# Ternary weight quantization with magnitude and sign on ScalarE, 2048-column projection tiles, and paired attention buffers

## Chip, cores and metric

The kernel runs on 8 cores of one Trainium2 chip. Each core takes one of the 8 sequences of the batch and holds no data in common with the others: every core prepares all the weights for itself and then computes the layer for its own 2048 tokens. The metric is the device time of the slowest core, in microseconds (us).

## The reference

One transformer layer in which attention and a feed-forward block stand side by side on the same normalized input, for `x` of 8 x 2048 x 2048 in float32:

```python
xn = _layernorm(x, axis=-1)
x = x + _L0_attn_ref(xn, wq, wk, wv, wo, q_gamma, k_gamma) + _L0_ffn_ref(xn, w_gate_up, w_proj)
```

Attention has 16 query heads on 4 key/value heads of 128, a root-mean-square norm on queries and keys, scores capped as `50*tanh(s/50)`, a causal mask and a softmax. The feed-forward block first turns its two weight matrices (16384 x 2048 and 2048 x 8192) into ternary ones, in groups of 64 along a row:

```python
w = w_fp32.astype(jnp.bfloat16)
w_g = w.reshape(-1, g)
scale = jnp.clip(jnp.mean(jnp.abs(w_g), axis=-1, keepdims=True), 1e-08, None)
q = jnp.clip(jnp.round(w_g / scale), -1, 1)
w_hat = (q * scale).reshape(w.shape)
```

and then computes `silu(gate) * up`, a root-mean-square norm and the projection back to 2048.

## The kernel before

The program has two blocks, one after the other, with a full drain of all DMAs between them.

The first block prepares weights. `wclass` (L264) runs over tiles of 128 rows of one weight matrix. For each tile POOL issues a DMA that brings the rows in as bf16 (L272) into one of two buffers `wnat`; for the two quantized matrices `quant_steps` (L226) makes the ternary tile in one of two buffers `what`; TensorE transposes it, eight 128 x 128 blocks at a time, into the one PSUM buffer `pW` (L286); ScalarE copies the eight blocks out (L307); and SP stores them to DRAM. The matrices follow each other: `wk` and `wv` (4 tiles each, kept in SBUF), `wq` (16 tiles), `wgu` (128 tiles of 2048 columns, quantized), `wo` (16 tiles), `wp` (16 tiles of 8192 columns, quantized).

All of `quant_steps` is on VectorE. Seven wide or narrow steps follow each other: the sum of magnitudes per group (L237), four narrow steps that make the scale and the threshold `th_f` and its negative `nth_f` (L240 to L251), the two comparisons `w > th` (L255, into `u_t`) and `w < -th` (L256, into `v_t`), their difference (L258), and the product with the scale (L261, into `what`).

How the transposed tile leaves depends on the matrix. For `wq` and `wgu` (mode "panel") the two copies fill `pstage`, two buffers, and one store of 512 KB goes out per tile (L311). For `wo` and `wp` (mode "dsgroup") four tiles together fill `dstage`, of which there is one, and after every fourth tile SP issues one store of 128 KB per 128 columns (L319): 16 stores for a tile of 2048 columns, 64 for one of 8192.

The second block runs over four slices of 512 tokens. Each slice has a layer norm with transposes (four token tiles), the K, V and Q projections, attention (4 token tiles x 16 heads, L589 to L676), the output projection, the gate/up products (L727 to L771) and the down projection (L805). One head of attention is a chain over the engines: scores on PE (L600), tanh on ACT (L607), mask and row maximum on DVE (L612 to L627), exp on ACT (L632), row sum, reciprocal and normalization on DVE (L638 to L645), transposes on PE (L654), copies on ACT (L659), the product with V on PE (L667), and a copy on DVE (L674). Tanh output `TB`, exp output `PB`, normalized `PBn` and transposed `PTB` have one buffer each inside `big_sb`.

What sets the order: every step is written with `pp.add` (L62), which appends it to the queue of its engine. Each engine runs its queue in the order of the calls; `add` works out from `reads` and `writes` which semaphores a step waits for. A step that waits holds up everything behind it on its engine. Between engines only the data counts, so a step that is called later can run earlier on another engine. Two lines of `add` matter below: a DMA that writes a DRAM tensor which the previous store from the same queue also writes waits for that store,

```python
                    else:
                        if eng in self.COMPUTE:
                            continue
                waits[sm] = max(waits.get(sm, 0), pv)
```

because SP is not one of the `COMPUTE` engines; and the first copy into `dstage` of a new group waits until all stores that read the old group have landed.

## Time and profile before

| | |
|---|---|
| timed runs of before | 10673.23 and 11217.42 us, median 10945.33 us |
| profiled execution | 10669.38 us |
| its span (slowest core, core 3) | 10667.7 us |
| spans of the 8 cores | 10639.2 to 10667.7 us |
| first block, weights (core 3) | 0 to 2834.81 us |
| of it `wgu` / `wo` / `wp` | 1505.06 / 166.66 / 1002.37 us |
| busy on core 3: PE / DVE / ACT | 4930.6 / 3550.1 / 2076.0 us |

The span runs from the first to the last instruction of the slowest core; the execution's own time is 1.7 us longer. A row of the time-ordered view has its start, its length, the engine, the line, what it writes and reads, and in square brackets how long the engine sat idle before it and on what it waited. "What" and "idle before" are averages only in the grouped views. All times are microseconds unless marked ns.

### The profile page before, as it was taken

What the parts mean: (1) busy time and instruction counts of PE and PEld (TensorE: products, weight loads), DVE (VectorE), ACT (ScalarE), POOL (GpSimd) and SP (SyncE); (2) the same over time, 40 slices, a digit from 0 to 9 for tenths busy, and PEclk for the clock granted to TensorE, in tenths of its full rate; (3) what the DMA queues carried; (4) which work ended last, traced back from release to release, by engine and by line L of the source; (5) the groups of instructions that cost most, each with busy time, mean ns of one, the idle gap of its engine ahead of it and who ended that gap; (6) DMA issues with size and microseconds to landing.
All of it is one profiled execution on the core that took longest, in us unless ns stands there. A gap on an engine that the chain in (4) does not pass through costs nothing.

```text
span 10667.7 us, 72365 instructions; the slowest of 8 cores (10639.2 to 10667.7 us)
## 1 busy us (share of the span) xinstructions
PE 4930.6 (46%) x24416; PEld 2447.2 (23%) x24416; DVE 3550.1 (33%) x4823; ACT 2076.0 (19%) x3538; POOL 140.6 (1%) x268
## 2 busy tenths in 40 slices
PE   2111111111141688652278864233888543335878
PEld 1111111001120333221133322111333221112333
DVE  3999992966233100133210013222000232221000
ACT  2111111111112110013311001343110124442110
POOL 0000000000000000000000000000000000000000
PEclk9999999999975899875599986555999765557999
DMA  5333334322100233300033420000334200001334
GB/s 119 89 89 90 90 89 95 78 73 59 53 32 0 91 118 121 112 32 0 0 107 118 127 92 30 0 0 8 122 117 131 75 22 0 0 0 54 118 113 136
DMA packets 353865, 747.31 MB, mean 70 GB/s; under 512 B 26592, under 2 KB 231648, under 8 KB 349408
## 3 DMA queue, kind: packets, MB, share of 16 engines
q1 hardware_dynamic: 319584, 587.49, 17.0%
q0 software_dynamic: 33920, 155.21, 7.4%
q8 instruction: 203, 3.33, 0.1%
q14 instruction: 158, 1.29, 0.0%
HBM read 730.01 MB, written 134.22 MB: 81 GB/s over the span
## 4 chain that ended last, share of the span: by engine, by line
PE 41%; DVE 13%; ACT 13%; issue 5%; DMA 1%; DVEq 0%; ACTq 0%; POOLq 0%; POOL 0%
PE p_out L821 9%; PE pB L754 8%; PE pA L742 8%; ACT big_sb L632 4%; DVE mst_sb L620 3%; PE pA L509 3%; PE pT L654 3%; ACT big_sb L659 3%; ACT big_sb L607 3%; PE p_out L667 3%; PE p_out L701 2%; DVE rkb_sb L537 2%; DVE big_sb L760 2%; ACT hsq L764 2%; PE pA L600 1%
## 5 line engine op out<-in xcount | busy, mean ns | idle before, releaser
L286 PE MATMUL pW<-ident_sb,what 128*128 128x128 bf16 x3072 | 388.6, 306 | 2008.7 <-DVE what L261 1322.3
L654 PE MATMUL pT<-ident_sb,big_sb 128*128 128x128 bf16 x2176 | 293.0, 304 | 1762.5 <-DVE big_sb L645 1602.7
L821 PE MATMUL p_out<-wst,big_sb 128*128 128x512 bf16 x4096 | 921.2, 389 | 107.5 <-DVE outb L833 107.5
L754 PE MATMUL pB<-xnT_sb,wst 128*128 128x512 bf16 x4096 | 925.8, 379 | 0.0
L742 PE MATMUL pA<-xnT_sb,wst 128*128 128x512 bf16 x4096 | 925.3, 379 | 0.0
L760 DVE TENSOR_TENSOR big_sb<-As,pB 128x512 bf16<-128x512 f32 x256 | 176.2, 688 | 2098.7 <-PE pB L754 2098.7
L286 PEld LDWEIGHTS pW<-ident_sb,what 128*128 128x128 bf16 x3072 | 297.3, 138 | 2099.9 <-issue 2099.9
L654 PEld LDWEIGHTS pT<-ident_sb,big_sb 128*128 128x128 bf16 x2176 | 204.4, 134 | 1903.4 <-issue 1903.4
L821 PEld LDWEIGHTS p_out<-wst,big_sb 128*128 128x128 bf16 x4096 | 408.5, 100 | 619.0 <-issue 159.0
L307 ACT COPY pstage<-pW 128x1024 bf16<-128x1024 bf16 x288 | 291.5, 1012 | 1313.7 <-PE pW L286 1292.0
L632 ACT ACTIVATE big_sb<-big_sb,mst_sb 128x512 bf16<-128x512 f32 (+3 forms) x640 | 414.1, 648 | 640.0 <-DVE mst_sb L627 640.0
L237 DVE TENSOR_REDUCE gsum<-wnat 128x32 f32<-128x2048 bf16 (+1 forms) x144 | 430.6, 2990 | 316.1 <-DMA wnat<-wp 182.8
L754 PEld LDWEIGHTS pB<-xnT_sb,wst 128*128 128x128 bf16 x4096 | 400.8, 98 | 483.3
L261 DVE TENSOR_TENSOR what<-u_t,sc_bf 128x2048 bf16<-128x2048 bf16 (+1 forms) x144 | 432.5, 3003 | 217.5 <-PE pW L286 202.4
L742 PEld LDWEIGHTS pA<-xnT_sb,wst 128*128 128x128 bf16 x4096 | 398.6, 97 | 439.1 <-issue 0.2
L255 DVE TENSOR_TENSOR u_t<-wnat,th_f 128x2048 bf16<-128x2048 bf16 (+1 forms) x144 | 432.5, 3003 | 15.9 <-DVE nth_f L251 1.2
L256 DVE TENSOR_TENSOR v_t<-wnat,nth_f 128x2048 bf16<-128x2048 bf16 (+1 forms) x144 | 431.3, 2995 | 0.0
L659 ACT COPY big_sb<-pT 128x1024 bf16<-128x1024 bf16 (+7 forms) x384 | 293.1, 763 | 677.6 <-PE pT L654 677.6
L674 DVE CAST big_sb<-p_out 128x128 bf16<-128x128 f32 x256 | 74.7, 292 | 1017.3 <-PE p_out L667 978.3
L833 DVE SCALAR_TENSOR_TENSOR outb<-p_out,invc_sb,xs_sb 128x512 f32<-128x512 f32 x64 | 46.6, 749 | 1014.0 <-PE p_out L821 921.9
L667 PE MATMUL p_out<-big_sb,v_sb 128*128 128x128 bf16 x2176 | 272.8, 306 | 224.0 <-ACT big_sb L659 224.0
L620 DVE TENSOR_REDUCE mst_sb<-big_sb 128x1 f32<-128x512 f32 (+3 forms) x640 | 352.1, 600 | 27.5 <-DVE big_sb L612 1.7
(92 smaller groups left out, 4706.9 us busy)
## 6 DMA issues: line engine op xcount, KB each, us to landing
wst<-wguT_s SPq DMA_DIRECT2D x512, 512.0 KB, 3.3
wst<-wpT_s SPq DMA_DIRECT2D x256, 512.0 KB, 3.7
wnat<-wgu POOLq DMA_DIRECT2D x128, 512.0 KB, 5.2
wguT_s<-pstage SPq DMA_DIRECT2D x128, 512.0 KB, 2.6
wnat<-wp POOLq DMA_DIRECT2D x16, 2048.0 KB, 14.5
wpT_s<-dstage SPq DMA_DIRECT2D x256, 128.0 KB, 1.7
wst<-wqT_s SPq DMA_DIRECT2D x64, 512.0 KB, 3.3
wst<-woT_s SPq DMA_DIRECT2D x64, 512.0 KB, 3.8
```

What stands on the lines that cost most here:

```text
L255: e.tensor_tensor(u3, w3, thb, ALU.is_gt)
L256: return e.tensor_tensor(v3, w3, nthb, ALU.is_lt)
L261: pp.add("vector", lambda e: e.tensor_tensor(h3, u3, scb, ALU.mult), reads=["ut", "scbf"], writes=[WH])
L286: ins = e.transpose(pW[:, b * 128:(b + 1) * 128], srcT[:, blk * 128:(blk + 1) * 128], ident_sb[:])
L620: ins = e.reduce_max(mst_sb[:, j:j + 1], TB[:, j * 512:j * 512 + nj], AX.X)
L632: pp.add("scalar", (lambda j=j, nj=nj: lambda e: e.activation(PB[:, j * 512:j * 512 + nj], TB[:, j * 512:j * 512 + nj], AF.Exp, bias=mst_s ...
L654: ins = e.transpose(pT[:, b * 128:(b + 1) * 128], PBn[:, c * 128:(c + 1) * 128], ident_sb[:])
L659: pp.add("scalar", (lambda r=r, n=n: lambda e: e.copy(PTB[:, r * 1024:r * 1024 + n * 128], pT[:, 0:n * 128]))(), reads=["pT"], writes=["PTB"])
L667: ins = e.matmul(pO[h % 2], v_sb[:, c * 512 + g * 128: c * 512 + (g + 1) * 128], PTB[:, c * 128:(c + 1) * 128], start=(c == 0), stop=(c == ...
L742: ins = e.matmul(pA[:], wst_sb[wr1][:, dc * 128:(dc + 1) * 128], xnT_sb[:, dc * 512:(dc + 1) * 512], start=(dc == 0), stop=(dc == DC - 1))
L754: ins = e.matmul(pB[:], wst_sb[wr2][:, dc * 128:(dc + 1) * 128], xnT_sb[:, dc * 512:(dc + 1) * 512], start=(dc == 0), stop=(dc == DC - 1))
L821: ins = e.matmul(p_out[:, t * 512:(t + 1) * 512], big_sb[:, hc * 512 + t * 128: hc * 512 + (t + 1) * 128], wst_sb[wr][:, (hc % 4) * 512:(h ...
```

## The change

Three edits are made together.

1. Quantization. Two ScalarE passes per tile are added at the head of `quant_steps`: the magnitude of the tile into `aw_t` and its sign into `sg_t`, one buffer each. On VectorE the second comparison and the negative threshold go; `|w| > th` takes the place of `w > th`, and its product with the sign takes the place of the difference.
2. Tiles of the projection weights. `wp` is now read as 64 tiles of 128 x 2048, four column blocks of 2048 per group of 512 rows, instead of 16 of 128 x 8192. `wnat`, `what`, `u_t` and `dstage` shrink to a quarter. A group of four tiles is stored with 16 stores.
3. Attention and layer norm. `TB`, `PB`, `PTB` and the small statistics get two sets that alternate from head to head; `PBn` goes, as the normalization is done in place. In the layer norm the squares and the normalized tile share the alternating `TB`.

```diff
-            wnat = [wsb("wnat0", [128, 8192], BF16), wsb("wnat1", [128, 8192], BF16)]
...
+            wnat = [wsb("wnat0", [128, 2048], BF16), wsb("wnat1", [128, 2048], BF16)]
...
+            sg_t = wsb("sg_t", [128, 2048], BF16)
+            aw_t = wsb("aw_t", [128, 2048], BF16)
...
-            dstage = wsb("dstage", [128, 64 * 512], BF16)
+            dstage = wsb("dstage", [128, 16 * 512], BF16)
...
+                pp.add("scalar", (lambda sl=sl, wcols=wcols: lambda e: e.activation(
+                    aw_t[:, 0:wcols], wnat[sl][:, 0:wcols], AF.Abs))(),
+                    reads=[WN], writes=["awt"])
+                pp.add("scalar", (lambda sl=sl, wcols=wcols: lambda e: e.activation(
+                    sg_t[:, 0:wcols], wnat[sl][:, 0:wcols], AF.Sign))(),
+                    reads=[WN], writes=["sgt"])
                 pp.add("vector", lambda e: e.tensor_reduce(
                     gsum[:, 0:G], w3, AX.X, ALU.add, apply_absolute_value=True),
                     reads=[WN], writes=["gsum"])
...
-                def cmps(e):
-                    e.tensor_tensor(u3, w3, thb, ALU.is_gt)
-                    return e.tensor_tensor(v3, w3, nthb, ALU.is_lt)
-                pp.add("vector", cmps, reads=[WN, "thf"], writes=["ut", "vt"])
-                pp.add("vector", lambda e: e.tensor_tensor(u3, u3, v3,
-                                                           ALU.subtract),
-                       reads=["ut", "vt"], writes=["ut"])
...
+                pp.add("vector", lambda e: e.tensor_tensor(u3, a3, thb, ALU.is_gt),
+                       reads=["awt", "thf"], writes=["ut"])
+                pp.add("vector", lambda e: e.tensor_tensor(u3, u3, s3, ALU.mult),
+                       reads=["ut", "sgt"], writes=["ut"])
                 pp.add("vector", lambda e: e.tensor_tensor(h3, u3, scb, ALU.mult),
                        reads=["ut", "scbf"], writes=[WH])
...
-            wclass(wp_d, 16, 8192, True, "dsgroup", dst=wpT_s, dstres="wpTs")
+            def wp_src(i):
+                g, cc, ii = i // 16, (i // 4) % 4, i % 4
+                row = (g * 4 + ii) * 128
+                return wp_d[row:row + 128, cc * 2048:(cc + 1) * 2048]
...
+            wclass(None, 64, 2048, True, "dsgroup", dst=wpT_s, dstres="wpTs",
+                   srcfn=wp_src, wrowfn=wp_row)
...
-        TB = big_sb[:, 8192:12288].bitcast(F32)
-        PB = big_sb[:, 12288:14336]
-        PBn = big_sb[:, 14336:16384]
-        PTB = big_sb[:, 16384:18432]
-        OT_sb = big_sb[:, 18432:26624]
+        OT_sb = big_sb[:, 8192:16384]
+        TBp = [big_sb[:, 16384:20480].bitcast(F32),
+               big_sb[:, 24576:28672].bitcast(F32)]
+        PBp = [big_sb[:, 20480:22528], big_sb[:, 28672:30720]]
+        PTBp = [big_sb[:, 22528:24576], big_sb[:, 30720:32768]]
...
+                    par = (t * HQ + h) % 2
+                    TB = TBp[par]
+                    PB = PBp[par]
+                    PTB = PTBp[par]
+                    mo = 16 * par
```

Place 1 is the queue of ACT in the `wgu` stage; `pstage0` and `pstage1` are the two store buffers of the tile, `sem_tensor` counts steps of PE, `sem_vector` of DVE, `sem_g_ws` stores, `sem_g_wnat` loads. Before, two tiles:

```order
L307 COPY pstage1<-pW 128x1024 [waits sem_g_ws1,sem_tensor]
L307 COPY pstage1<-pW 128x1024 [waits sem_tensor]
L307 COPY pstage0<-pW 128x1024 [waits sem_g_ws0,sem_tensor]
L307 COPY pstage0<-pW 128x1024 [waits sem_tensor]
L307 COPY pstage1<-pW 128x1024 [waits sem_g_ws1,sem_tensor]
```

And the same place now:

```order
L241 ACTIVATE sg_t<-wnat0 128x2048 [waits sem_vector]
L313 COPY pstage0<-pW 128x1024 [waits sem_g_ws0,sem_tensor]
L313 COPY pstage0<-pW 128x1024 [waits sem_tensor]
L238 ACTIVATE aw_t<-wnat1 128x2048 [waits sem_g_wnat1,sem_vector]
L241 ACTIVATE sg_t<-wnat1 128x2048 [waits sem_vector]
L313 COPY pstage1<-pW 128x1024 [waits sem_g_ws1,sem_tensor]
L313 COPY pstage1<-pW 128x1024 [waits sem_tensor]
```

The magnitude and the sign of a tile stand behind both copies of the tile before it.

Place 2 is SP's queue in the `wp` stage; `sem_scalar` counts steps of ACT, `sem_g_wpTs` the landed stores of this matrix. Before, two groups of four tiles:

```order
L319 DMA wpT_s<-dstage 128x512 [waits sem_scalar]
L319 DMA wpT_s<-dstage 128x512 [waits sem_g_wpTs] x63
L319 DMA wpT_s<-dstage 128x512 [waits sem_g_wpTs,sem_scalar]
L319 DMA wpT_s<-dstage 128x512 [waits sem_g_wpTs] x63
L319 DMA wpT_s<-dstage 128x512 [waits sem_g_wpTs,sem_scalar]
```

And now:

```order
L326 DMA wpT_s<-dstage 128x512 [waits sem_scalar]
L326 DMA wpT_s<-dstage 128x512 [waits sem_g_wpTs] x15
L326 DMA wpT_s<-dstage 128x512 [waits sem_g_wpTs,sem_scalar]
L326 DMA wpT_s<-dstage 128x512 [waits sem_g_wpTs] x15
L326 DMA wpT_s<-dstage 128x512 [waits sem_g_wpTs,sem_scalar]
```

The same 256 stores of the same size stand in 16 groups instead of four, and each still waits for the one before it.

Place 3 is PE's queue in attention, two heads of a token tile with 16 key blocks; `pA` and `pB` are the score buffers, `pT` holds the transposed probabilities, `p_out` the product with V. Before:

```order
L600 MATMUL pB<-knT_sb,big_sb 128x512 [waits sem_scalar]
L654 MATMUL pT<-ident_sb,big_sb 128x128 [waits sem_vector]
L654 MATMUL pT<-ident_sb,big_sb 128x128 x7
L654 MATMUL pT<-ident_sb,big_sb 128x128 [waits sem_scalar]
L654 MATMUL pT<-ident_sb,big_sb 128x128 x7
L667 MATMUL p_out<-big_sb,v_sb 128x128 [waits sem_scalar]
L667 MATMUL p_out<-big_sb,v_sb 128x128 x15
L600 MATMUL pA<-knT_sb,big_sb 128x512
```

And now:

```order
L624 MATMUL pB<-knT_sb,big_sb 128x512 [waits sem_scalar]
L683 MATMUL pT<-ident_sb,big_sb 128x128 [waits sem_scalar,sem_vector]
L683 MATMUL pT<-ident_sb,big_sb 128x128 x7
L683 MATMUL pT<-ident_sb,big_sb 128x128 [waits sem_scalar]
L683 MATMUL pT<-ident_sb,big_sb 128x128 x7
L697 MATMUL p_out<-big_sb,v_sb 128x128 [waits sem_scalar]
L697 MATMUL p_out<-big_sb,v_sb 128x128 x15
L624 MATMUL pA<-knT_sb,big_sb 128x512
```

Nothing moved here: the scores of a head still stand behind the product with V of the head before it, and only one wait gained a second semaphore.

## Rows read from the trace of the kernel before

**Rows 1.** Head of the profile's page.
```profile
span 10667.7 us, 72365 instructions; the slowest of 8 cores (10639.2 to 10667.7 us)
```
**Rows 2.** Windows (`wgu`, `wo`, `wp`): length, busy us by engine, PEclk, DMA share, GB/s.
```profile
153.90:1658.96 1505.06, 257.02 (x2032) 196.73 (x2032) 1407.35 (x1279) 257.05 (x254) 67.53 (x128) 1.00 0.37 90
1665.78:1832.44 166.66, 32.38 (x256) 24.79 (x256) 0.00 (x0) 32.38 (x32) 8.44 (x16) 1.00 0.40 88
1832.44:2834.81 1002.37, 129.53 (x1024) 99.05 (x1024) 640.41 (x160) 129.54 (x129) 7.39 (x14) 1.00 0.28 69
```
**Rows 3.** Timeline of `wgu`: first tile's L261, one steady tile, last tile's L261.
```profile
163.60 2.29 DVE L261 TENSOR_TENSOR what<-u_t,sc_bf 128x2048 bf16<-128x2048 bf16 x1
...
705.03 2.29 DVE L261 TENSOR_TENSOR what<-u_t,sc_bf 128x2048 bf16<-128x2048 bf16 x1
707.24 2.28 DVE L237 TENSOR_REDUCE gsum<-wnat 128x32 f32<-128x2048 bf16 x1
...
707.47 1.01 PE L286 MATMUL pW<-ident_sb,what 128*128 128x128 bf16 x8 [8.48 <-DVE what L261]
708.58 1.01 ACT L307 COPY pstage<-pW 128x1024 bf16<-128x1024 bf16 x1 [8.47 <-PE pW L286]
...
710.58 0.17 DVE L251 TENSOR_SCALAR nth_f<-sc_f 128x32 f32<-128x32 f32 x1
...
710.84 1.01 ACT L307 COPY pstage<-pW 128x1024 bf16<-128x1024 bf16 x1 [1.25 <-PE pW L286]
710.86 2.29 DVE L255 TENSOR_TENSOR u_t<-wnat,th_f 128x2048 bf16<-128x2048 bf16 x1
713.06 2.28 DVE L256 TENSOR_TENSOR v_t<-wnat,nth_f 128x2048 bf16<-128x2048 bf16 x1
715.45 1.23 DVE L258 TENSOR_TENSOR u_t<-u_t,v_t 128x2048 bf16<-128x2048 bf16 x1
...
716.78 2.29 DVE L261 TENSOR_TENSOR what<-u_t,sc_bf 128x2048 bf16<-128x2048 bf16 x1
...
1658.96 2.29 DVE L261 TENSOR_TENSOR what<-u_t,sc_bf 128x2048 bf16<-128x2048 bf16 x1
```
**Rows 4.** ACT: two line groups by shape (busy, mean ns), then two timeline rows.
```profile
L413 ACT ACTIVATE big_sb<-xs_sb 128x2048 f32<-128x2048 f32 x16 | 30.6, 1912 | 841.2 <-DMA xs_sb<-x 841.2
L764 ACT ACTIVATE hsq<-big_sb 128x512 bf16<-128x512 bf16 x256 | 161.1, 629 | 929.3 <-DVE big_sb L760 929.3
...
2855.57 1.01 ACT L450 COPY xnT_sb<-pT 128x1024 bf16<-128x1024 bf16 x1 [1.25 <-PE pT L444]
2856.48 1.91 ACT L413 ACTIVATE big_sb<-xs_sb 128x2048 f32<-128x2048 f32 x1
```
**Rows 5.** Timeline of `wo`, ACT, where one group of `dstage` ends and the next begins.
```profile
1683.32 1.01 ACT L307 COPY dstage<-pW 128x1024 bf16<-128x1024 bf16 x1 [1.25 <-PE pW L286]
...
1716.59 1.01 ACT L307 COPY dstage<-pW 128x1024 bf16<-128x1024 bf16 x1 [32.25 <-DMA woT_s<-dstage]
```
**Rows 6.** Timeline of `wp`: ACT and DVE behind the first 64 stores; the last 64.
```profile
2182.03 1.01 ACT L307 COPY dstage<-pW 128x1024 bf16<-128x1024 bf16 x1 [156.46 <-DMA wpT_s<-dstage]
...
2197.94 8.69 DVE L261 TENSOR_TENSOR what<-u_t,sc_bf 128x8192 bf16<-128x8192 bf16 x1 [76.98 <-PE pW L286]
...
2717.15 115.25 SPq L319 DMA_DIRECT2D wpT_s<-dstage  x64
```
**Rows 7.** Attention: a wait of PE (total, times, longest), then one timeline place.
```profile
PE pT L654 <- DVE big_sb L645: 1602.7, 256, 9.2
...
9011.00 1.65 PE L667 MATMUL p_out<-big_sb,v_sb 128*128 128x128 bf16 x14 [1.03 <-ACT big_sb L659]
9012.45 0.63 PE L600 MATMUL pA<-knT_sb,big_sb 128*128 128x512 bf16 x1
```
**Rows 8.** Table loads of ACT at one line, from the line groups.
```profile
L607 ACT ACT_TABLE_LOAD x4 | 5.1, 1283 | 21.0 <-DVE rqc_sb L552 15.7 <-PE pB L600 5.3
```
**Rows 9.** DMA issues by line: count, size, median us from issue to landing.
```profile
wnat<-wgu POOLq DMA_DIRECT2D x128, 512.0 KB, 5.2
```

More of the change, by code:

```diff
@@ L271, in wclass @@
                     PS = f"pstage{sl}"
-                    pp.add("gpsimd", (lambda i=i, sl=sl: lambda e: e.dma_start(
-                        out=wnat[sl][:, 0:wcols],
-                        in_=src[i * 128:(i + 1) * 128, :]))(), writes=[WN],
+                    if srcfn is None:
+                        sfn = (lambda i=i: lambda: src[i * 128:(i + 1) * 128, :])()
+                    else:
+                        sfn = (lambda i=i: lambda: srcfn(i))()
+                    pp.add("gpsimd", (lambda sfn=sfn, sl=sl, wcols=wcols:
+                                      lambda e: e.dma_start(
+                        out=wnat[sl][:, 0:wcols], in_=sfn()))(), writes=[WN],
                         group=f"g_{WN}")
@@ L630, in build @@
+                    pp.add("vector", (lambda J=J, mo=mo: lambda e: e.reduce_max(
+                        mst_sb[:, mo + 4:mo + 5], mst_sb[:, mo:mo + J], AX.X))(),
+                        reads=[RMS], writes=[RMS])
+                    pp.add("vector", (lambda mo=mo: lambda e: e.tensor_scalar_mul(
+                        mst_sb[:, mo + 5:mo + 6], mst_sb[:, mo + 4:mo + 5],
+                        -CAP))(),
+                        reads=[RMS], writes=[RMS])
                     for j in range(J):
@@ L638, in build @@
[L638 to L644 removed]
+                            AF.Exp, bias=mst_sb[:, mo + 5:mo + 6], scale=CAP,
@@ new lines, in build @@
+                            accum_out=mst_sb[:, mo + 8 + j:mo + 9 + j]))(),
+                            reads=[RTB, RMS], writes=[RPB, RMSS])
+                    pp.add("vector", (lambda J=J, mo=mo: lambda e: e.reduce_sum(
+                        mst_sb[:, mo + 12:mo + 13], mst_sb[:, mo + 8:mo + 8 + J],
+                        AX.X))(),
+                        reads=[RMSS], writes=[RMSS2])
+                    pp.add("vector", (lambda mo=mo: lambda e: e.reciprocal(
+                        mst_sb[:, mo + 13:mo + 14], mst_sb[:, mo + 12:mo + 13]))(),
+                        reads=[RMSS2], writes=[RMSS2])
@@ L672, in pv @@
                         return ins
-                    pp.add("tensor", pv, reads=["PTB"] + vres, writes=[PO])
+                    pp.add("tensor", pv, reads=[RPTB] + vres, writes=[PO])
                     pp.add("vector", (lambda h=h, t=t: lambda e: e.tensor_copy(
```

121 lines of the change are left out of this document (58 added, 63 removed).

## The prediction

> **What bounds the kernel now.** I read the head of the page first: one core's span is 10667.7 us and the profiled execution took 10669.38 [rows 1]. The sum below is made against that execution. It agrees with the lower of the two timed runs, 10673.23; the median, 10945.33, is the middle of two runs that lie 5% apart and is no base for a sum of durations.
>
> Second, the windows of the weight stages. They are one after the other and nothing of the second block runs beside them, so whatever they gain or lose reaches the end. In the 1505 us of `wgu` DVE is busy for 1407, ACT and PE for 257 each: DVE bounds that stage. In `wp` DVE is busy for only 640 of 1002 us, so something else bounds part of it [rows 2].
>
> Third, the timeline of one `wgu` tile. From one L261 to the next it is 11.75 us, all DVE [rows 3]. PE and ACT work in its shadow: the transposes start 2.44 us after L261, the first copy at 3.55, the second copy runs from 5.81 to 6.82; then ACT waits 8.47 us for the next tile. From the first tile's L261 (163.60) to the last's (1658.96) there are 127 periods, a mean of 11.775 us; the 0.025 over the steady tile is small irregularities, and I add 0.03 for them below.
>
> Fourth, the places where `dstage` changes hands. In `wo` the last copy of a group ends at 1684.33 and the next starts at 1716.59: 16 stores of 128 KB, each waiting for the one before it, hold ACT for 32.25 us, 2.0 us per store [rows 5]. In `wp` 64 stores hold ACT for 156.46 us (2.44 each); DVE works two tiles ahead meanwhile and loses only 76.98. The last 64 are issued in 115.25 us, 1.80 each [rows 6].
>
> Fifth, attention. PE waits 1602.7 us in all for the normalized probabilities, 256 times, once per head. The scores of the next head start right behind the product with V of the head before it, in PE's order [rows 7].
>
> **Edit 1, the quantization.** On DVE one comparison goes (713.06 less 710.86, 2.20 us) and one narrow step, L251 at 710.58, of which no more than its 0.17 us can be saved; as such steps overlap I take 0.10. The comparison that stays, the product with the sign (in place of the difference, same shapes and types) and the product with the scale I take at the durations of the rows they replace. DVE alone would then need 2.21 (L261 to L237) + 3.52 (L237 to the comparison) + 2.39 + 1.33 = 9.45 us per tile [rows 3].
>
> But the order rows of ACT put the magnitude of tile i+1 behind both copies of tile i, and these copies wait for tile i to be quantized and transposed. So the shadow becomes part of a ring: L261 of tile i, transposes, copy, transposes, copy, magnitude of i+1, comparison, product with the sign, L261 of i+1. Only `aw_t`'s place in ACT's queue does this; the data of tile i+1 was there long before. The ring, from rows:
>
> - L261 to the end of the second copy: 6.82 us [rows 3]; the next pass starts 0.10 before a copy ends, as the square at 2856.48 does behind the copy that ends at 2856.58: 6.72 [rows 4].
> - The magnitude pass over 128 x 2048: the trace has none. The nearest row, a square of the same size from float32, takes 1.91 us. Below, it cannot undercut the 512-column pass from bf16, 0.63; above, four of those give 2.52 [rows 4]. I take 1.91, the row of equal size: 8.63.
> - Hand-over to DVE, 0.10 as from PE to ACT in rows 3: 8.73, when the comparison starts. DVE has been ready since 5.73, so it idles for 3.0 us.
> - Comparison to product 2.39, product to L261 1.33 [rows 3]: 12.45. The sign pass starts at 8.53 and ends by 10.44, before the product at 11.12 asks for it; its cover is the comparison.
>
> With 0.03 added a tile takes 12.48 us, where it took 11.775. The first tile still gains 2.3, as ACT is free when it arrives: its L261 comes at 161.3. The last comes at 161.3 + 127 x 12.48 = 1746.3 instead of 1658.96: **+87 us** for `wgu`. `wo` is not quantized and stays at 166.66 [rows 2]. The loads keep their cover: a buffer is now freed by the sign pass instead of L256, and its load, 5.2 us from issue to landing [rows 9], is not asked for until a whole period later.
>
> **Edit 2, `wp` in 64 tiles.** The number, size and chain of the 256 stores stay, but `dstage` now changes hands 16 times. Of a group of four tiles, the first is quantized while the 16 stores of the group before it run; its copy starts when they have landed. Its second copy is done 3.27 us later (708.58 to 711.85, rows 3), and only then comes the next magnitude pass, which waits in the queue behind the held copies. So DVE can no longer work two tiles ahead, and three ring periods follow: 32.3 + 3.27 + 3 x 12.48 = 73.0 us per group. Sixteen groups are 1168; the last 16 stores, with nothing beside them, cost 16 x 1.80 [rows 6] plus 2.5 to the next block's start (2834.81 less the end of the last issue at 2832.40): 31. Together 1199, against 1002.37 before [rows 2]: **+197 us**. For the stores inside, 1.80 and 2.44 each are the ends from rows 6; I take the 2.0 of rows 5, the same 16 stores with one load of the same size beside them.
>
> **Edit 3, attention and layer norm: 0.** The alternating buffers free ACT's tanh and DVE's writes from readers of the head before. But no wait of that kind ends last: tanh waits for the scores, and these stand behind the product with V in PE's queue, unchanged in the order rows, so the heads cannot overlap. Bounds: a gain of 1602.7 if the waits of rows 7 were all filled, a loss of some 0.1 us for an extra wait in each of 256 heads, 26. I take 0. In the layer norm the square of the next token tile already follows the copy at once [rows 4], and still stands behind it.
>
> **Sum.** 10669.4 + 87 + 197 = 10953.4, say **10954 us**, 2.7% above before. With stores at 31.5 to 34 us per group and the pass 0.03 either way, the forecast's own range is 10925 to 11000.
>
> **Rivals.**
>
> *Heads overlap (faster).* The two buffer sets are what such an overlap needs. From the point where a head's scores stand ahead of the previous head's transposes on PE, up to 1602.7 us of waiting could be filled: 10954 - 1603 = 9351. Against it: the order rows show PE's queue unmoved. Chance 0.03.
>
> *The passes are hidden (faster).* If the magnitude of tile i+1 reached DVE before it had its threshold, 5.73 us after L261, DVE's 9.45 would decide. `wgu` then takes 127 x (11.775 - 9.45) = 295 less, 297 with the first tile. In a `wp` group two tiles would be ready when the stores land, and it would take about 51 us: 16 x 51 + 31 = 847, 155 less. Together 10217. For it: ACT idles 8.47 us per tile. Against it: that idle time lies ahead of the copies in its queue. Chance 0.03.
>
> *Slower, but within 2%.* Stores inside the groups at 1.80 us make 28.8 instead of 32.3: 56 us less, 10898. With a pass 0.09 shorter on the 175 tiles in a ring (127 + 48) it is 10882. For it: the rate of the last 64 stores. Against it: those had no loads beside them, and these have one per group. Chance 0.12.
>
> *Dearer stores.* At the 2.44 of the first 64, 39.1 per group: 109 more, 11063. For it: the loads of all eight cores still run in this stage. Against it: those 64 had four times the load size beside them. Chance 0.07.
>
> *Tables.* Copies and squares follow tanh in this kernel without a load of their own, and a load takes 1.28 us [rows 8]; no row shows magnitude or sign. If the sign needs another table, its pass ends at 11.72 in the ring, 0.8 too late: 175 x 0.8 = 140 more, 11094. If the magnitude needs a reload as well, 1.28 more in each: 11318. The Trainium skill (ScalarE: Activation LUTs, on table sets) says that cheap functions, abs among them, are in every set, and names sign only in a list of accuracies; by that rule at most one load is added in all. It agrees with the missing loads at copies and squares here. Chance 0.06.
>
> **How the numbers follow.** The forecast has the rest, 0.69. Faster by over 2% (about what a measurement of this kernel can tell from no change): 0.03 + 0.03 = 0.06. Within 2%: 0.12. Slower: 0.69 + 0.07 + 0.06 = 0.82. The range reaches below the third rival, to 10860, and above the dearer stores and the first price of the tables, to 11110; what is left out is the two faster ones and the dearest table case.
>
> **What would show it right or wrong.** In the profile after: the step that takes L261's place every 12.4 to 12.5 us in `wgu`, with DVE idle some 3.0 us before each comparison and released by ACT; the magnitude pass at 1.9 us starting as the second copy ends; 15 waits of ACT for the stores of `wpT_s`, each some 28.7 us (32.3 less the 3.6 of the two passes ahead of the held copy); the next block starting near 3119 instead of 2834.81; attention's heads as long as before, and PE's wait before the transposes still near 1600. A period near 9.5, table loads in the weight block, or a first block under 2900 us would make the prediction wrong.

## The result, and the profile after

The changed kernel is slower: its ratio to the kernel before is 1.0307, with a 95% interval from 1.0277 to 1.0338. The prediction said 1.0267 (10954 against 10669.4), with a range up to 11110 us. The lowest times of the changed kernel lie between 10983 and 10999 us, those of the kernel before, in all the comparisons, between 10666 and 10681. The plain median over the eleven timed runs of the changed kernel, 11184.95, lies above the predicted range: in 7 of the 11 the cores of one die, once of both, show a lower granted clock (0.78 to 0.82 instead of 0.83), and the ratio leaves these runs out.

The head of the page after, the counterpart of [rows 1]; the profiled execution took 10998.94 us:

```profile
span 10997.4 us, 74897 instructions; the slowest of 8 cores (10963.3 to 10997.4 us)
```

The windows of core 3, the core whose rows stand ahead of the prediction: first the second block, then `wgu` from its first to its last product with the scale, then `wp`. The columns are those of [rows 2].

```profile
core 3: us, PE busy (x) PEld busy (x) DVE busy (x) ACT busy (x) POOL busy (x), PEclk, DMA share, GB/s
3133.26:10963.40 7830.14, 4458.97 (x20704) 2086.17 (x20704) 1499.78 (x3380) 1605.26 (x3073) 43.09 (x80) 0.76 0.20 65
159.95:1752.58 1592.63, 256.97 (x2032) 196.47 (x2032) 1107.94 (x1017) 715.13 (x508) 67.01 (x127) 1.00 0.36 84
1927.11:3133.26 1206.15, 129.50 (x1024) 99.03 (x1024) 558.42 (x512) 360.50 (x256) 32.71 (x62) 1.00 0.26 57
```

The reader is to see two things. DVE has less to do and its stage is longer: 1107.94 us busy in `wgu` instead of 1407, while the stage ends 93.6 us later (1752.58 against the 1658.96 of [rows 3]). And `wp` takes 1206.15 instead of 1002.37. With 1.0 from `wo`, the first block ends 298.4 us later (3133.26 against 2834.81), and the second block of this core is as long as before (7830.14; before, 10667.7 less 2834.81 is 7832.9). The end of the first block differs from core to core, in the kernel before from 2813.4 to 2834.8, and core 3 is the last there. On average over the eight cores it moves from 2824.5 to 3131.6, by 307.1 us.

One `wgu` tile of core 7, in order of time, as [rows 3] show one of before. L244 is the sum of magnitudes, L258 the comparison, L260 the product with the sign, L262 the product with the scale (in L261's place), L238 and L241 the magnitude and sign passes, L313 the copies:

```profile
696.01 2.29 DVE L262 TENSOR_TENSOR what<-u_t,sc_bf 128x2048 bf16<-128x2048 bf16 x1
...
698.45 1.01 PE L292 MATMUL pW<-ident_sb,what 128*128 128x128 bf16 x8 [9.24 <-DVE what L262]
699.56 1.01 ACT L313 COPY pstage<-pW 128x1024 bf16<-128x1024 bf16 x1 [5.64 <-PE pW L292]
...
701.46 0.18 DVE L255 TENSOR_SCALAR th_f<-sc_f 128x32 f32<-128x32 f32 x1
701.82 1.01 ACT L313 COPY pstage<-pW 128x1024 bf16<-128x1024 bf16 x1 [1.25 <-PE pW L292]
702.73 1.92 ACT L238 ACTIVATE aw_t<-wnat 128x2048 bf16<-128x2048 bf16 x1
...
704.54 1.90 ACT L241 ACTIVATE sg_t<-wnat 128x2048 bf16<-128x2048 bf16 x1
704.81 2.29 DVE L258 TENSOR_TENSOR u_t<-aw_t,th_f 128x2048 bf16<-128x2048 bf16 x1 [3.17 <-ACT aw_t L238]
...
707.21 1.23 DVE L260 TENSOR_TENSOR u_t<-u_t,sg_t 128x2048 bf16<-128x2048 bf16 x1
708.54 2.29 DVE L262 TENSOR_TENSOR what<-u_t,sc_bf 128x2048 bf16<-128x2048 bf16 x1
```

From L262 to L262 it is 12.53 us. DVE has its threshold at 701.64 and stands still for 3.17 us until ACT has made the magnitude. ACT made it late because the pass stands behind the copy of 701.82, which is work on the tile before. In before, the wait of 8.47 us on ACT lay in front of the copies; now 5.64 of it is still there, in the same place, and cannot be used.

One hand-over of `dstage` in `wp`, core 3, the counterpart of [rows 5] and [rows 6]:

```profile
2078.78 1.01 ACT L313 COPY dstage<-pW 128x1024 bf16<-128x1024 bf16 x1 [1.25 <-PE pW L292]
2079.69 1.91 ACT L238 ACTIVATE aw_t<-wnat 128x2048 bf16<-128x2048 bf16 x1
2079.87 31.37 SPq L326 DMA_DIRECT2D wpT_s<-dstage  x16
2081.50 1.90 ACT L241 ACTIVATE sg_t<-wnat 128x2048 bf16<-128x2048 bf16 x1
...
2085.50 2.29 DVE L262 TENSOR_TENSOR what<-u_t,sc_bf 128x2048 bf16<-128x2048 bf16 x1
...
2112.77 1.01 ACT L313 COPY dstage<-pW 128x1024 bf16<-128x1024 bf16 x1 [29.38 <-DMA wpT_s<-dstage]
...
2115.03 1.01 ACT L313 COPY dstage<-pW 128x1024 bf16<-128x1024 bf16 x1 [1.25 <-PE pW L292]
2115.94 1.91 ACT L238 ACTIVATE aw_t<-wnat 128x2048 bf16<-128x2048 bf16 x1
2117.75 1.90 ACT L241 ACTIVATE sg_t<-wnat 128x2048 bf16<-128x2048 bf16 x1
2118.02 2.29 DVE L258 TENSOR_TENSOR u_t<-aw_t,th_f 128x2048 bf16<-128x2048 bf16 x1 [26.54 <-ACT aw_t L238]
```

The tile whose last product starts at 2085.50 waits for ACT, ACT waits for the 16 stores until 2112.77, and DVE waits 26.54 us for a magnitude that is queued behind the held copies. It works one tile ahead and no further.

Four groups of the page after (busy us, mean ns of one, idle before, releaser):

```profile
L683 PE MATMUL pT<-ident_sb,big_sb 128*128 128x128 bf16 x2176 | 292.9, 304 | 1760.5 <-DVE big_sb L673 1600.7
...
L258 DVE TENSOR_TENSOR u_t<-aw_t,th_f 128x2048 bf16<-128x2048 bf16 x192 | 440.1, 2292 | 973.7 <-ACT aw_t L238 973.4
...
L313 ACT COPY dstage<-pW 128x1024 bf16<-128x1024 bf16 x160 | 161.9, 1012 | 949.2 <-DMA wpT_s<-dstage 430.7
...
L238 ACT ACTIVATE aw_t<-wnat 128x2048 bf16<-128x2048 bf16 x192 | 367.4, 1914 | 0.3 <-DMA wnat<-wp 0.3
```

These groups are those of core 7. DVE loses 973.4 us to the magnitude pass. The magnitude pass itself waits only 0.3 us for anything: it is late by its place in the queue alone. The 430.7 us are the 15 holds inside `wp`. In attention PE waits 1600.7 us for the normalized probabilities, where it waited 1602.7 [rows 7].

### The profile page after: what moved, and what is told of

Same layout as the page of the kernel before. It is cut to its first block, busy times and chain, and to the rows that moved or that the text cites. A ratio compares the mean times of both kernels' runs of the same rounds, so it can differ in the third digit from the quotient of the medians.

```text
span 10997.4 us, 74897 instructions; the slowest of 8 cores (10963.3 to 10997.4 us)
## 1 busy us (share of the span) xinstructions
PE 4953.3 (45%) x24416; PEld 2450.9 (22%) x24416; DVE 3174.0 (29%) x4919; ACT 2769.9 (25%) x3922; POOL 165.9 (2%) x316
## 4 chain that ended last, share of the span: by engine, by line
PE 40%; DVE 13%; ACT 12%; issue 5%; DMA 1%; DVEq 0%; ACTq 0%; POOLq 0%; POOL 0%
PE p_out L851 9%; PE pB L784 8%; PE pA L772 8%; ACT big_sb L659 4%; DVE mst_sb L645 3%; PE pA L526 3%; PE pT L683 3%; ACT big_sb L689 3%; ACT big_sb L631 3%; PE p_out L697 2%; PE p_out L731 2%; DVE rkb_sb L554 2%; DVE big_sb L790 2%; ACT hsq L794 1%; PE pA L624 1%
## 5 line engine op out<-in xcount | busy, mean ns | idle before, releaser
L683 PE MATMUL pT<-ident_sb,big_sb 128*128 128x128 bf16 x2176 | 292.9, 304 | 1760.5 <-DVE big_sb L673 1600.7
L851 PE MATMUL p_out<-wst,big_sb 128*128 128x512 bf16 x4096 | 940.5, 395 | 116.2 <-DVE outb L863 116.2
L258 DVE TENSOR_TENSOR u_t<-aw_t,th_f 128x2048 bf16<-128x2048 bf16 x192 | 440.1, 2292 | 973.7 <-ACT aw_t L238 973.4
L313 ACT COPY pstage<-pW 128x1024 bf16<-128x1024 bf16 x288 | 291.5, 1012 | 942.5 <-PE pW L292 929.5
L244 DVE TENSOR_REDUCE gsum<-wnat 128x32 f32<-128x2048 bf16 x192 | 437.5, 2279 | 299.3 <-DMA wnat<-wp 171.3
L262 DVE TENSOR_TENSOR what<-u_t,sc_bf 128x2048 bf16<-128x2048 bf16 x192 | 440.1, 2292 | 20.3 <-DVE u_t L260 0.5
L778 ACT ACTIVATE As<-pA 128x512 f32<-128x512 f32 x256 | 153.2, 598 | 1027.4 <-PE pA L772 1027.3
L313 ACT COPY dstage<-pW 128x1024 bf16<-128x1024 bf16 x160 | 161.9, 1012 | 949.2 <-DMA wpT_s<-dstage 430.7
L794 ACT ACTIVATE hsq<-big_sb 128x512 bf16<-128x512 bf16 x256 | 161.3, 630 | 929.6 <-DVE big_sb L790 929.6
L238 ACT ACTIVATE aw_t<-wnat 128x2048 bf16<-128x2048 bf16 x192 | 367.4, 1914 | 0.3 <-DMA wnat<-wp 0.3
```

The costliest lines, as they stand in the source:

```text
L244: pp.add("vector", lambda e: e.tensor_reduce(gsum[:, 0:G], w3, AX.X, ALU.add, apply_absolute_value=True), reads=[WN], writes=["gsum"])
L258: pp.add("vector", lambda e: e.tensor_tensor(u3, a3, thb, ALU.is_gt), reads=["awt", "thf"], writes=["ut"])
L262: pp.add("vector", lambda e: e.tensor_tensor(h3, u3, scb, ALU.mult), reads=["ut", "scbf"], writes=[WH])
L313: pp.add("scalar", (lambda dfn=dfn, n=n: lambda e: e.copy(dfn(), pW[:, 0:n * 128]))(), reads=["pW"], writes=[wres])
L683: ins = e.transpose(pT[:, b * 128:(b + 1) * 128], PB[:, c * 128:(c + 1) * 128], ident_sb[:])
L851: ins = e.matmul(p_out[:, t * 512:(t + 1) * 512], big_sb[:, hc * 512 + t * 128: hc * 512 + (t + 1) * 128], wst_sb[wr][:, (hc % 4) * 512:(h ...
```

## The experiments

The theory was that of the prediction: the magnitude's place in ACT's queue makes a ring, the ring costs 0.7 us per tile in `wgu`, and in `wp` it also takes away the tiles that DVE worked ahead during the stores. The rivals were that the sign pass or its tables cost the time, that the smaller tiles of `wp` cost it by themselves, or that the attention edit does.

### One edit at a time

**Edit 1 alone**: the kernel before with the two passes for all tiles of 2048 columns, and the old steps for those of 8192.

```diff
-                        quant_steps(wcols, sl)
+                        (quant_act if wcols == 2048 else quant_steps)(wcols, sl)
```

> Edit 1 alone: wgu is quantized with the magnitude and sign passes of ACT, wp keeps 16 tiles of 8192 columns and its comparisons on DVE, attention is as before. Theory of the ring (the next tile's magnitude waits in ACT's queue behind this tile's copies): the wgu tile takes 12.52 us as in the changed kernel, wp its 1002 us as before, so 127 x (12.52 - 11.775) less 2.3 = 92 us more than before, 10672 + 92 = 10764. Rival (a DVE pass fewer is a gain wherever the tile is DVE's): 9.45 us per tile, 297 us less, 10375. Rival (the extra time came from the second block): no change in the first block, 10672.

The lowest times are 10771 to 10778 us, some 1% above the lowest of before (10666 to 10674); the ratio, which takes in runs of before up to 10752, is 1.0058 with an interval from 1.0024 to 1.0092. On core 3 the first square of the second block starts at 2941.36 instead of 2844.64, +96.7. From its first to its last product with the scale (168.88 to 1761.49) `wgu` takes 1592.61 us, as long as in the changed kernel and 97.25 longer than before (1495.36): 127 periods, each 0.77 longer, where 0.705 was forecast. The rival that expected 297 us less fell, and so did the one that put the loss into the second block.

**Edit 2 alone**: the kernel before with `wp` in 64 tiles and the old quantization.

```diff
-            dstage = wsb("dstage", [128, 64 * 512], BF16)
+            dstage = wsb("dstage", [128, 16 * 512], BF16)
...
-            wclass(wp_d, 16, 8192, True, "dsgroup", dst=wpT_s, dstres="wpTs")
+            wclass(None, 64, 2048, True, "dsgroup", dst=wpT_s, dstres="wpTs",
+                   srcfn=wp_src, wrowfn=wp_row)
```

> Edit 2 alone: wp in 64 tiles of 2048 columns, all of the quantization on DVE, attention as before. Theory (in the changed kernel the loss of wp comes from the ring, which lets DVE do only one tile while 16 stores hold ACT): with the comparisons on DVE two tiles are ready when the stores land, a group of four takes 32.7 + 20.9 = 53.6 us, wp 16 x 53.6 + 31 = 889 instead of 1002, so 10672 - 113 = 10559, faster than before. Rival (16 hand-overs of dstage instead of 4 are the loss, whatever the engine): about 73 us per group, wp near 1199, 10870.

The two lowest times are 10643.6 and 10644.0 us, 22 to 30 under the lowest of before (10666 to 10674). The ratio, 0.9903 with an interval from 0.9874 to 0.9932, says more than that, because it takes in runs of before up to 10752; by itself it would be no verdict on a difference this small. The first block decides: it ends between 2785.8 and 2806.7 on the eight cores, where it ended between 2813.4 and 2834.8 before, 28.4 us earlier on average. The sign was right and the size was not. On core 3 the first square starts at 2808.51, 36 us earlier, and a group of four tiles takes 58.1 us on average. In order of time on core 3, the loads that POOL issues during one hold and the copy that ends it; then the summary of the 16 stores of that hold:

```profile
2130.32 0.53 POOL L278 DMA_DIRECT2D wnat<-wp  x1 [11.22 <-DVE v_t L256]
2142.07 0.53 POOL L278 DMA_DIRECT2D wnat<-wp  x1 [11.22 <-DVE v_t L256]
2153.81 0.53 POOL L278 DMA_DIRECT2D wnat<-wp  x1 [11.22 <-DVE v_t L256]
...
2164.73 1.01 ACT L312 COPY dstage<-pW 128x1024 bf16<-128x1024 bf16 x1 [38.45 <-DMA wpT_s<-dstage]
```

```profile
L325 SPq DMA_DIRECT2D wpT_s<-dstage x16: 319/320/320, 2126.4 to 2162.9; - x16
...
DMA to landing us min/median/max: 1.7/1.7/5.5
```

DVE works two tiles ahead here, so three loads are issued during one hold instead of one, and one store behind each of them is late: the store issues around the first load stand at 2126.36, 2128.16, 2130.24, 2132.51 and only then 2138.11. The slowest landing is 5.5 us where most take 1.7. The same summary for the hold of the changed kernel shown above, with one load beside it, is this:

```profile
L326 SPq DMA_DIRECT2D wpT_s<-dstage x16: 319/320/320, 2079.9 to 2110.9; - x16
...
DMA to landing us min/median/max: 1.7/1.8/4.3
```

This holds for the whole stage. Of the 256 stores of `wp` on core 3, 44 take over 3 us with edit 2 alone (3.3 to 5.5) and 15 in the changed kernel (4.0 to 5.5), one per hold; each of them was issued within 3.5 us behind a load. What the holds cost ACT on core 3 (total, times, longest), first with edit 2 alone, then in the changed kernel, where 3.61 us of the two passes lie ahead of each wait:

```profile
ACT dstage L312 <- DMA wpT_s<-dstage: 558.8, 15, 39.1
```

```profile
ACT dstage L313 <- DMA wpT_s<-dstage: 428.7, 15, 30.0
```

**Edit 3 alone**: the kernel before with the alternating buffers.

```diff
+        TBp = [big_sb[:, 16384:20480].bitcast(F32),
+               big_sb[:, 24576:28672].bitcast(F32)]
+        PBp = [big_sb[:, 20480:22528], big_sb[:, 28672:30720]]
+        PTBp = [big_sb[:, 22528:24576], big_sb[:, 30720:32768]]
```

> Edit 3 alone: weights prepared as before, attention and layer norm with two buffer sets and the normalization in place. Theory: no change, 10672 within 15 us, PE's wait before the transposes of probabilities near 1600 us as before. Rival (the buffers let heads overlap): over 300 us less. Rival (they add some 30 us, which would be the part of the measured loss that the forecast lacks): 10702.

The ratio is 1.0009 with an interval from 0.9954 to 1.0065, and PE's wait for the normalized probabilities adds up to 1604.3 us. The edit alone changes nothing that can be measured.

On core 3 the edits alone move the first square by +96.7, -36.1 and -13.2 (2831.49 with edit 3). The last number is a warning: edit 3 leaves the first block as it was, so a single core of a single execution is good to some 13 us. On average over the eight cores the end of the first block moves by +97.2, -28.4 and +1.0, together +69.8; all three at once move it by +307.1. So some 237 us belong to edits 1 and 2 together. A group of four takes 58.1 us with edit 2 alone and 73.0 in the changed kernel; sixteen times the difference is 238. That is the lost work ahead.

### The sign pass

**Without the sign pass.**

```diff
-                pp.add("scalar", (lambda sl=sl, wcols=wcols: lambda e: e.activation(
-                    sg_t[:, 0:wcols], wnat[sl][:, 0:wcols], AF.Sign))(),
-                    reads=[WN], writes=["sgt"])
...
-                pp.add("vector", lambda e: e.tensor_tensor(u3, u3, s3, ALU.mult),
-                       reads=["ut", "sgt"], writes=["ut"])
+                pp.add("vector", lambda e: e.tensor_tensor(u3, u3, a3, ALU.mult),
+                       reads=["ut", "awt"], writes=["ut"])
```

> The changed kernel without the sign pass on ACT; the product on DVE stays, with the magnitude in place of the sign, so the sign of the weights is left out. Theory: the sign pass lies beside the comparison and costs nothing, so the wgu tile stays at 12.52 us and the first block at about 3130 us. Rival (ACT is short of time): 1.8 us less per tile on 175 tiles, 317 us less.

One execution took 10987.72 us, and the first square of core 3 starts at 3144.33, against 3144.49 with the sign pass. DVE still waits 3.17 us per tile for the magnitude. In this place the sign pass, 1.90 us of ACT in each of 192 tiles, costs nothing.

**The sign ahead of the magnitude**, the two calls exchanged:

```diff
                 pp.add("scalar", (lambda sl=sl, wcols=wcols: lambda e: e.activation(
-                    aw_t[:, 0:wcols], wnat[sl][:, 0:wcols], AF.Abs))(),
-                    reads=[WN], writes=["awt"])
-                pp.add("scalar", (lambda sl=sl, wcols=wcols: lambda e: e.activation(
                     sg_t[:, 0:wcols], wnat[sl][:, 0:wcols], AF.Sign))(),
                     reads=[WN], writes=["sgt"])
+                pp.add("scalar", (lambda sl=sl, wcols=wcols: lambda e: e.activation(
+                    aw_t[:, 0:wcols], wnat[sl][:, 0:wcols], AF.Abs))(),
+                    reads=[WN], writes=["awt"])
```

> The changed kernel with the two ACT passes swapped, sign before magnitude. Theory: the magnitude is on the ring and the sign is not, so swapping puts one more pass of 1.81 us on it: a wgu tile of 14.3 us, 127 + 48 tiles, 317 us more in the first block, near 3447 instead of 3130. Rival (DVE or the stores set the period): no change.

The timeline of `wgu` in that kernel (L238 is now the sign, L241 the magnitude; slowest core):

```profile
704.26 1.91 ACT L238 ACTIVATE sg_t<-wnat 128x2048 bf16<-128x2048 bf16 x1
...
706.08 1.90 ACT L241 ACTIVATE aw_t<-wnat 128x2048 bf16<-128x2048 bf16 x1
708.15 2.29 DVE L258 TENSOR_TENSOR u_t<-aw_t,th_f 128x2048 bf16<-128x2048 bf16 x1 [4.79 <-ACT aw_t L241]
...
711.87 2.29 DVE L262 TENSOR_TENSOR what<-u_t,sc_bf 128x2048 bf16<-128x2048 bf16 x1
```

The period is 14.32 us (this L262 and the one before it, at 697.55), longer by 1.79 than with the magnitude first, which is one pass less its overlap. The first square of core 3 starts at 3467.16, +322.7. The same instructions, two of them exchanged on one engine, cost 323 us: the price is in the queue, not in the work.

### Undoing the order, the single buffer, and both

**The passes of the next tile ahead of this tile's copies**, with two buffers for each result. `load(i)` issues the tile's DMA and then its two passes:

```diff
+                if quant:
+                    load(0)
                 for i in range(ntiles):
...
+                        if i + 1 < ntiles:
+                            load(i + 1)
                         quant_steps(wcols, sl)
```

> The changed kernel with the magnitude and sign of tile i+1 put in ACT's queue ahead of the copies of tile i, two buffers each. Theory: the ring opens and DVE's own 9.45 us per tile decides: wgu 127 x (12.52 - 9.48) = 386 us less, and in wp two tiles are ready when the stores land, 57.5 instead of 73.5 us per group, 256 less; the first block ends near 2490 instead of 3130. Rival (the tile is bound by ACT's work or by the loads): the period stays above 12.

The timeline of `wgu` on core 3 (L260 comparison, L262 product with the sign, L264 with the scale, L228 and L231 the passes, L322 the copies):

```profile
706.18 2.29 DVE L264 TENSOR_TENSOR what<-u_t,sc_bf 128x2048 bf16<-128x2048 bf16 x1
...
711.63 0.18 DVE L257 TENSOR_SCALAR th_f<-sc_f 128x32 f32<-128x32 f32 x1
711.91 2.29 DVE L260 TENSOR_TENSOR u_t<-aw_t,th_f 128x2048 bf16<-128x2048 bf16 x1
711.98 1.01 ACT L322 COPY pstage<-pW 128x1024 bf16<-128x1024 bf16 x1 [1.25 <-PE pW L301]
712.89 1.91 ACT L228 ACTIVATE aw_t<-wnat 128x2048 bf16<-128x2048 bf16 x1
...
714.31 1.23 DVE L262 TENSOR_TENSOR u_t<-u_t,sg_t 128x2048 bf16<-128x2048 bf16 x1
714.70 1.90 ACT L231 ACTIVATE sg_t<-wnat 128x2048 bf16<-128x2048 bf16 x1
715.64 2.29 DVE L264 TENSOR_TENSOR what<-u_t,sc_bf 128x2048 bf16<-128x2048 bf16 x1
```

The period is 9.46 us, the sum of DVE's own steps that the prediction gave as 9.45, and in `wgu` DVE no longer waits for ACT. The passes have the same length as in the changed kernel; they now serve a tile further on. The first block of core 3 ends at 2518.2, 615 us earlier than in the changed kernel, where 642 was expected: `wgu` gave its 388, `wp` less than its 256, as a group takes 59 us there instead of 57.5 and DVE still waits once per group for a magnitude behind held copies (344.8 us in 16 waits). The execution took 10471.19 us: faster than both kernels.

**Two buffers `dstage`**, the ring left as it is:

```diff
-            dstage = wsb("dstage", [128, 16 * 512], BF16)
+            dstage = [wsb("dstage0", [128, 16 * 512], BF16),
+                      wsb("dstage1", [128, 16 * 512], BF16)]
```

with `dstage[(i // 4) % 2]` in the copies and the stores.

> The changed kernel with two dstage buffers that alternate from group to group; passes, tiles and stores as they are. Theory: the copies no longer wait for the 16 stores of the group before, 32.7 us of stores lie beside 4 x 12.52 = 50.1 us of ring, and a wp group takes 50.1 instead of 73.5: 16 x 23.4 = 374 us less, and some 60 less in wo, where stores then follow each other without a gap; the first block ends near 2690 instead of 3130. Rival (the stores themselves bound wp): no change, as their number and chain stay.

No copy waits for a store of `wp` any more, and a tile of that stage takes 12.52 us, the ring. The first block of core 3 ends at 2733.5, 400 us earlier, and some 40 us behind the expected end. Most of what is missing was a miscount: sixteen groups were given the saving, but `wp` has only fifteen holds inside, and its last stores lie bare as before. From the first `wp` copy to the block's end it is 822.5 us instead of 1168.5, 346 less where 374 was expected. The stores of `wo` gave 54 instead of 60: that matrix is not quantized, its copies follow each other quickly, its 64 stores are issued in 165.16 us, 2.58 each, and ACT still waits for them three times (the third time with the first copy of `wp`), 73.5 us in all on core 3, instead of four times and 131.0.

**Both**, two buffers and the passes ahead, the two diffs above put together:

> The passes one tile ahead and two dstage buffers together, stores still chained. Theory: a wgu tile takes 9.5 us; in wp a load beside a chained store costs 2.7 us on top of 1.87 per store, so 16 stores and 4 loads take 40.7 us, more than DVE's 4 x 9.48 = 37.9, and the stores bound a group at 41: first block near 2210. Rival (loads cost the stores nothing): 37.9 per group, DVE has no gaps, first block near 2165.

The first block ends at 2198.7 and the execution took 10051.43 us. Now the stores bound `wp`: 636.68 us for 256 of them, 2.49 each, 39.8 per group, where DVE would need 4 x 9.46 = 37.8. The waits of core 3 (total, times, longest) show what is left:

```profile
ACT dstage L323 <- DMA wpT_s<-dstage: 171.8, 14, 14.7
...
ACT dstage L323 <- DMA woT_s<-dstage: 82.1, 4, 25.3
```

**One store of 2 MB per group** in place of 16 of 128 KB, in the changed kernel:

```diff
-                        for hb in range(nb):
...
-                                in_=dstage[:, hb * 512:(hb + 1) * 512]))(),
...
+                            out=dst[row * 128:(row + nb) * 128, :].rearrange(
+                                "(b p) c -> p b c", p=128),
+                            in_=d[:].rearrange("p (b c) -> p b c", c=512)))(),
```

> The changed kernel with one store of 2 MB per group of four tiles in place of 16 chained ones of 128 KB; one dstage buffer. Theory (what holds ACT is 16 times the latency of a small store, not the bytes): a store of 512 KB lands in 2.6 us, so one of 2 MB should in 3 to 10 us, at most the 9.3 us that lie between a group's last copy and the next copy anyway; a wp group falls from 73.5 to 50 to 52 us, wo loses most of its three waits of 32 us, and the first block ends near 2700 instead of 3130. Rival (the bytes take the 32 us): no change.

The DMA issues of core 3 (count, size, median us from issue to landing) and one place of the timeline:

```profile
wpT_s<-dstage SPq DMA_DIRECT2D x16, 2048.0 KB, 9.2
...
woT_s<-dstage SPq DMA_DIRECT2D x4, 2048.0 KB, 14.2
```

```profile
2048.01 1.01 ACT L313 COPY dstage<-pW 128x1024 bf16<-128x1024 bf16 x1 [8.88 <-DMA wpT_s<-dstage]
```

The hold shrinks from some 29 us to at most 9.1: ACT waits for these stores ten times, 68.9 us in all, instead of fifteen times and 428.7, and the second block of core 3 starts at 2702.90, 430 us earlier. So the length of the hold is the chain, 16 stores each waiting for the one before it, and not the bytes. The execution's 10721.26 us understate this: its second block took 7963.1 us on core 3, 133 more than in the changed kernel, and the edit has no instruction there.

### What the alternating buffers need

**The next head's scores ahead of this head's transposes**, in the changed kernel: the steps of each head are recorded in three parts (scores to row maximum, exp to normalization, transposes to the copy after V) and written in another order.

```diff
+            play(0)
+            for k in range(nh):
+                play(3 * k + 1)
+                if k + 1 < nh:
+                    play(3 * k + 3)
+                play(3 * k + 2)
```

> The changed kernel with attention's queues rewritten: the scores, tanh and maximum of head h+1 are called between the normalization and the transposes of head h. Same buffers, same instructions. Theory: the two buffer sets pay once PE's order lets them; a head with 14 key blocks falls from 16.3 us to some 10, attention loses about 1000 us of its 2870, PE's wait before the transposes falls from 1600 below 700; the time is near 9980. Rival (the chain of a head is bound by DVE or ACT work, not by the order): less than 200 us gained.

The transposes' group on core 3 and the window of the second block:

```profile
L692 PE MATMUL pT<-ident_sb,big_sb 128*128 128x128 bf16 x2176 | 292.7, 303 | 334.9 <-ACT big_sb L698 160.2 <-DVE big_sb L681 149.4 <-ACT big_sb L638 23.5
```

```profile
3132.00:9596.00 6464.00, 4455.62 (x20704) 2089.57 (x20704) 1493.69 (x3380) 1581.02 (x3073) 43.11 (x80) 0.81 0.25 78
```

The wait for the normalized probabilities falls from 1600.8 us to 149.4 on this core, and the second block from 7830 to 6464. PE is busy for 4455.62 us there, as in the changed kernel (4458.97), so the gain is made of waits. The one execution took 9603.14 us, 1396 less than the profiled one of the changed kernel; I had expected some 1000. The new order with the two buffer sets is worth 13% of the time; the two sets with edit 3's order are worth nothing. Whether the order needs the second sets was not run: in it the exp of the next head still stands behind this head's transposes, so one set might have done as well.

### All together

**Passes ahead, two buffers and the head order**, the three diffs put together:

> Passes one tile ahead, two dstage buffers and the rewritten order of heads together. Theory: the first block gives 925 us as without the heads, attention 1395 as with the heads alone, and the two do not touch: 10983 - 925 - 1395 = 8663. Rival (the heads' gain depends on the state of the first block): off by over 100 us.

The lowest time is 8672.93 us, 10 above the expected 8663, so the gains of the two blocks do add up; the ratio to the kernel before is 0.8131, with an interval from 0.8096 to 0.8166.

**The same with one store per group**, the diff of that store on top:

> The same with one store of 2 MB per group. Theory: the stores no longer bound wp, a group takes DVE's 37.9 us, and wo loses its waits: some 100 us less than the version with chained stores, near 8560. Rival (a large store beside the loads slows these): no gain over the chained stores.

The lowest time is 8556.72 us, with the cores' spans from 8536 to 8555. In this kernel no copy waits for a store of `wp`, and the first square of core 3 starts at 2099.43 instead of 3144.49. It is the fastest of the kernels tried, some 20% under the kernel before (10666 beside it); no interval was worked out for it.

## Where the prediction was right, and the step that failed

**The step that failed: the base of the sum.** The prediction made its sum against one execution, 10669.38, and set the other timed run of before, 11217.42, aside as "no base for a sum of durations". It then put the spread between executions at nothing: neither the sum nor the range has a term for it. The eleven timed runs of the changed kernel lie between 10983.37 and 11475.31, and their median, 11184.95, is 75 us above the upper end of the range (11110) and 231 above the sum. The ten of before lie between 10670.62 and 11217.42, so the spread was there before the change; its cause stays open. Against the lowest times, the sum holds: 10983 to 10999 for 10954. What follows is about these.

**What bounds the kernel, and the sum of stages.** Right: on core 3 all of the difference arose in the first block, +298.4 us at its end, and -2.8 in the second block. The sum has +284 for the first block, which is too little: it is +298.4 on core 3 and +307.1 on average over the cores. The next two paragraphs name the terms. The forecast's own range, 10925 to 11000, is wider than the terms it is drawn from; 31.5 to 34 us per group and 0.03 per pass give 10935 to 10986.

**The ring (edit 1).** Right in mechanism, shown by three runs: with the passes ahead the period is 9.46 us, with the sign first 14.32, without the sign unchanged. The period was forecast at 12.48 and is 12.54 on core 3 (1752.58 less 159.95, over 127). The term at fault is the hand-over from ACT to DVE, taken as the 0.10 of PE to ACT: the pass ends at 704.65 and the comparison starts at 704.81, 0.16 to 0.17. The other terms came out as taken: 6.72 to the magnitude's start (702.73 less 696.01), a pass of 1.92, 2.40 and 1.33 on DVE. Over 127 periods that is 97 us on every core where 89.5 was forecast. The 2.3 us that the first tile was to gain can't be told: it comes at 159.95 on core 3 instead of 163.60, but between 156.9 and 163.6 on the cores of before and between 154.8 and 163.5 on those of the changed kernel. In all, `wgu` ends 93.6 us later on core 3 where 87 was forecast.

**`wp` in 64 tiles (edit 2).** Right in mechanism: 1206 us where 1199 was forecast. The 15 holds inside come to 428.7 us of ACT's waiting on core 3, 28.58 each where 28.7 was forecast; with the 3.61 of the two passes ahead of the held copy that is 32.2 per group against 32.3. A group takes 32.2 + 3.27 + 3 x 12.52 = 73.0. What I undersized is the first hold, of the last `wo` stores: the first `wp` copy starts at 1964.79, 37.7 after the end of the last `wo` copy at 1927.11. That is 5 of the 7 us missing; the longer period is most of the rest. The base was off as well: the 1002.37 of core 3 is the longest `wp` stage of the eight cores of before (984 to 1002, on average 992), so the stage grew by 214 us on average and not by 197.

The price of a store was right where it was used and wrong where I carried it on. The prediction took 2.0 us per store from a place with one load beside the 16 stores, and the ring lets one load run beside each hold. With edit 2 alone there are three, and ACT waits 37.3 us per hold (558.8 in 15) instead of 32.7, so edit 2 alone saved 28 us and not the expected 113.

**Attention and layer norm (edit 3): 0.** Right. Edit 3 alone makes no measurable difference, and the run with another order shows that the order of the queues was the reason, as read from the order rows.

**The rivals.** "Tables" fell: the passes are 1.91 and 1.90 us in 192 tiles, and the first block has one table load, as before:

```profile
L313 ACT ACT_TABLE_LOAD x1 | 1.3, 1283 | 22.3 <-PE pW L292 22.3
```

This agrees with the rule of the Trainium skill (ScalarE: Activation LUTs, on table sets) that was weighed there, and goes one step past it: the sign, which the page doesn't list among the cheap functions, needed no load of its own either. Two readings of that rival were loose. Its first price is 0.7 us per tile by its own numbers (11.72 + 0.10 less 11.12), not 0.8. And not every square and copy is without a load: in the kernel before, one of 1283 ns stands ahead of the first copy (L307) and one ahead of the first square (L413, at 2843.34), which [rows 8] don't show. "The passes are hidden" and "heads overlap" were real gains that this order of the queues gave away: 615 us in the first block for the one, 1366 us in the second block of core 3 for the other. "Dearer stores" (39.1 per group) and the cheaper ones of the rival within 2% (28.8) did not happen in `wp`: 32.2 lies at the value taken from `wo`.

**What stays open.** The slowest core of the profiled execution, core 7, has a longer second block: 7869.1 us (10997.4 less 3128.28) against 7830.1 on core 3. Its matmuls of the down projection are part of it, 940.5 us busy against 919.6. The change is hardly the reason: in the timed run of 10983.37 us all eight cores lie between 10954 and 10982. What made core 7 longer in the other was not found out.

## What to carry to other kernels

Work given to an idle engine is worth what its place in that engine's queue allows: look at which instruction stands ahead of it and what that one waits for, not at the engine's idle share. A pass that prepares the next tile belongs ahead of the instructions that finish the current one; called ahead of the current tile's comparison, as here, it needs a second buffer, as the comparison still has to read the first. A second buffer without a changed order, as in attention here, buys nothing; and two edits that each cost or gain little alone can cost much more together when one takes the slack that the other lived on, so price each stage with all edits in it.

## What the runs showed of the hardware that was not expected

A store of 128 KB usually lands 1.7 us after its issue; those that take over 3 us in `wp` (3.3 to 5.5) were each issued right behind a load of 512 KB, so a chain of such stores is priced by the number of loads beside it. One store of 2 MB lands in 9.2 us, where the chain of 16 that carries the same bytes took 31 to 34. And the gain of overlapping two heads was larger than expected: 1366 us in the second block of core 3, where PE had waited 1600.8.
